# Attention and experts on one core: the softmax shift reaches the queries by a VectorE transposition and transfers

**Trace summary.** How to read it: one execution, slowest core, us unless ns; L and a number is a source line. 1 busy time by engine, 2 the same in 40 slices (tenths; PEclk the granted TensorE clock), 3 DMA queues, 4 the chain that set the end, 5 groups by cost and what they waited for, 6 DMA issues and landing times.

```text
span 801.9 us, 12764 instructions
## 1 busy us (share of the span) xinstructions
PE 767.9 (96%) x4736; PEld 309.5 (39%) x4774; DVE 683.3 (85%) x810; ACT 608.2 (76%) x1196; POOL 137.8 (17%) x257
## 2 busy tenths in 40 slices
PE   9999999999999999999999999999999999999986
PEld 4463333333333333334433333334433333333443
DVE  8869999999999899897799899897799989899236
ACT  5538888888888787886688788786688878788762
POOL 5561112000001112013011112004011110104012
PEclk9979999999999999999999999999999999999999
DMA  9623400000002000020001000020001000011020
GB/s 347 244 85 106 135 21 20 21 21 20 20 19 57 14 18 20 20 73 21 18 24 54 24 20 21 20 74 21 9 26 50 29 14 14 14 31 50 11 63 13
DMA packets 16995, 37.78 MB, mean 47 GB/s; under 512 B 3486, under 2 KB 3870, under 8 KB 15774
## 3 DMA queue, kind: packets, MB, share of 16 engines
q1 hardware_dynamic: 16502, 35.85, 13.5%
q10 hardware_dynamic: 432, 1.13, 0.4%
HBM read 23.47 MB, written 13.62 MB: 46 GB/s over the span
## 4 chain that ended last, share of the span: by engine, by line
PE 81%; DVE 10%; ACT 5%; issue 2%; POOL 1%; DMA 1%; DVEq 0%; ACTq 0%; POOLq 0%
PE XB L686 29%; PE EB L660 28%; PE MB L639 15%; DVE TOPS L1229 6%; ACT PR L1030 3%; PE EB L726 2%; ACT QP L990 2%; PE EB L671 1%; PE MB L739 1%; PE XB L561 1%; POOL MBC L1460 1%; DMA XG<-x 1%; DVE XG L1391 1%; DVE PR L1186 1%; PE EB L512 0%
## 5 line engine op out<-in xcount | busy, mean ns | idle before, releaser
L1229 DVE TENSOR_REDUCE TOPS<-MB 128x2 f32<-128x1024 f32 x512 | 605.4, 1220 | 79.8 <-PE MB L639 77.3
L1030 ACT ACTIVATE PR<-EB 128x512 f32<-128x512 f32 x1024 | 535.0, 602 | 102.9 <-PE EB L660 99.5
L686 PE MATMUL XB<-PR,VV 128*16 128x512 f32 x2048 | 269.2, 597 | 0.7 <-ACT PR L1030 0.7
L660 PE MATMUL EB<-QP,KR 36*128 36x512 f32 x768 | 234.7, 477 | 11.9 <-ACT PR L1030 10.9
L660 PEld LDWEIGHTS EB<-QP,KR 36*128 36x128 f32 x768 | 100.1, 183 | 189.1 <-ACT PR L1030 179.3
L639 PE MATMUL MB<-KR,QP 33*128 33x512 f32 x768 | 142.4, 431 | 2.5 <-DVE TOPS L1229 1.8
L1475 POOL TENSOR_TENSOR SHIFT<-NEGMAX,ZERO 128x8 bf16<-128x8 f32 x32 | 7.3, 229 | 577.3 <-DVE NEGMAX L1236 577.3
L639 PEld LDWEIGHTS MB<-KR,QP 33*128 33x128 f32 x768 | 72.6, 185 | 50.5 <-DVE TOPS L1229 48.5
L660 PE MATMUL EB<-QP,K 36*128 36x512 f32 x256 | 79.5, 477 | 3.9 <-ACT PR L1030 3.9
L660 PEld LDWEIGHTS EB<-QP,K 36*128 36x128 f32 x256 | 35.2, 186 | 65.4 <-ACT PR L1030 63.5
L686 PEld LDWEIGHTS XB<-PR,VV 128*16 128x16 f32 x2048 | 33.4, 94 | 63.7 <-ACT PR L1030 43.4
(11 more groups left out here) (187 smaller groups left out, 374.6 us busy)
## 6 DMA issues: line engine op xcount, KB each, us to landing
attn_sums<-AS SPq DMA_DIRECT2D x31, 256.0 KB
QP<-q_parts SPq DMA_DIRECT2D x124, 32.0 KB
KR<-k_parts SPq DMA_DIRECT2D x24, 128.0 KB
MBC<-masks SPq DMA_DIRECT2D x3, 1024.0 KB, 5.0
EARLY<-rope SPq DMA_DIRECT2D x4, 512.0 KB, 9.0
EARLY<-w_up SPq DMA_DIRECT2D x1, 2048.0 KB, 13.8
EARLY<-w_down SPq DMA_DIRECT2D x1, 2048.0 KB, 18.8
k_parts<-PART SPq DMA_DIRECT2D x4, 512.0 KB, 4.5
```

The source lines that it names most:

```text
L660: nc.tensor.matmul(bank, keys(v % NP)[at, tile * P:(tile + 1) * P], QP[at, v % NP, :], start=True, stop=True).then_inc(ring_full, 1)
L686: mm = nc.tensor.matmul(XB[32 * j:32 * j + VW, :], VV[:, q, 2 * s + e, col:col + VW], PR[:, s % 2, j, :], start=(s == 0), stop=(s == STEPS ...
L1030: nc.scalar.activation(PR[:, s % 2, j, :], bank, ACT.Exp, scale=SCALE).then_inc(ring_taken, 1)
L1229: nc.vector.tensor_reduce(TOPS[:, w % 2, :, t, n], MB[:, 2 * (f % 2):2 * (f % 2) + 2, :], AX.X, ALU.max).then_inc(max_taken, 1)
```

**Old kernel.**

- time, median of 3 runs: 803.78 us (800.54 to 984.11)
- the profiled execution: time, span: 803.72 us, 801.9 us
- granted TensorE clock, mean: 0.991
- busy: TensorE / VectorE / ScalarE / GpSimd: 96% / 85% / 76% / 17%
- chain that ended last: TensorE / VectorE / ScalarE: 81% / 10% / 5%

**Reference program.**

```python
q, k = _rope(q, k)
scores = jnp.einsum('bhnd,bhmd->bhnm', q, k) / jnp.sqrt(jnp.asarray(d, x.dtype))
attn = jax.nn.softmax(scores, axis=-1)
out = jnp.einsum('bhnm,bhmd->bhnd', attn, v)
...
x = x + ga * attention(h)
h = _layernorm(x, axis=-1) * (1 + cb) + sb
x = x + gb * experts(h)        # top 2 of 8: up to 512, down to 128
```

**Change tried.** The shift of unit 0 goes the old way. For the others VectorE makes the negated maximum a second time, rounded to the format of the queries, into a tile HILO, GpSimd subtracts to get the remainder, and VectorE transposes both in blocks of 32 by 32 into TURNED. Four transfers a unit then write two shift rows into each half of QP. So that a row of TURNED comes out in the order of the queries, the fills of units 1 to 31 read every fourth query as weights. The fills run three steps ahead instead of two; the last step of each unit keeps one product whose result nobody reads, and the first steps of unit 0 get one each. In the preparation two fills, the split and three expert products change places; loads of later keys and queries are issued within the first units. The scores of units 1 to 31 contract over 35 rows instead of 36.

```diff
-LEAD = 2
+LEAD = 3
-K_SCORE = PROD + SHIFT_PARTS
+K_FIRST = PROD + SHIFT_PARTS
+K_SCORE = PROD + 3
+BLOCK = 32
...
-    if s == SHIFT_STEP and v + 1 < UNITS:
-        return "shift", v + 1
...
+            def load_shift(w):
+
+                sp.wait_ge(turned, w)
+                for a in range(2):
+                    for part in range(2):
+                        r = HALF * a + PROD + 1 + part
+                        sp.dma_start(QP[r:r + 1, w % NP, :].bitcast(F32).rearrange("x (b n) -> x b n", n=P),
+                                     TURNED[2 * part + a:P:BLOCK, w % 2, :]).then_inc(shift_in[w % 2], 16)
...
+            load_shift(1)
+            wait_saved(PROJ)
             for v in range(1, UNITS):
                 c, r = behind(v)
+                if v in (1, 2, 3, 4):
...
+                    k_ones(v + 3)
+                    load_k(v + 3)
+                if v in (1, 2, 3):
+                    load_q(v + 4)
...
+                if v + 1 < UNITS:
+                    load_shift(v + 1)
...
-                    mm = nc.tensor.matmul(MB[:, 2 * (f % 2) + a, :], QP[at, p, t * P:(t + 1) * P],
+                    queries = QP[at, p, t * P:(t + 1) * P] if w == 0 else QP[at, p, t:CW:TPC]
+                    mm = nc.tensor.matmul(MB[:, 2 * (f % 2) + a, :], queries,
                                           keys(p)[at, n * CW:(n + 1) * CW], start=True, stop=True)
...
-                if s == 0 and j == 0:
+                if v == 0 and s == 0 and j == 0:
                     pe.wait_ge(ring_taken, ring.place["shift", v] + 1)
-                    pe.wait_ge(odd_shift, v + 1)
+                    pe.wait_ge(odd_shift, 1)
+                elif s == 0 and j == 0:
+                    pe.wait_ge(shift_in[v % 2], 64 * ((v + 1) // 2))
...
+                if (v, s) == (0, 0):
+                    for j in range(3):
+                        score(v, s, j)
+                    fold_expert(5)
+                    fill(f)
+                    fold_expert(6)
+                    fill(f + 1)
+                    fold_expert(7)
+                    return
                 score(v, s, 0)
                 if f < FILLS * UNITS:
                     fill(f)
                     fill(f + 1)
-                if item_at(v, s) and item_at(v, s)[0] != "y":
+                if item_at(v, s) and item_at(v, s)[0] != "y" or s == STEPS - 1 and v + 1 < UNITS:
+                    keep_clock(bank_free(("score", v, s, 1)), 1)
+                if v == 0 and s < 4:
                     keep_clock(bank_free(("score", v, s, 1)), 1)
...
-            shift_rows(0)
             fill(18)
+            shift_rows()
             fold_expert(3)
             fill(19)
             fold_expert(4)
+            fill(20)
+            fill(21)
...
                 nc.vector.tensor_reduce(NEGMAX[:, w % 2, :], TOPS[:, w % 2, :, :, :].rearrange("p a t n -> p (a t) n"), AX.X, ALU.max,
                                         negate=True).then_inc(negmax_done, 1)
+                if w >= 1:
...
+                    nc.vector.tensor_reduce(HILO[:, w % 2, :, 0:2].rearrange("p t a -> p a t"), TOPS[:, w % 2, :, :, :], AX.X, ALU.max,
+                                            negate=True).then_inc(max_hi, 1)
+
+            def turn(w):
+
+                dve.wait_ge(max_hi, w)
+                dve.wait_ge(max_lo, w)
+                if w >= 3:
+                    dve.wait_ge(shift_in[w % 2], 64 * ((w - 1) // 2))
+                nc.vector.transpose(TURNED[:, w % 2, :].rearrange("p (r t) -> p t r", t=TPC),
+                                    HILO[:, w % 2, :, :].bitcast(F32)).then_inc(turned, 1)
...
-                    if i == 2 * SHIFT_STEP:
-                        odd_shift_out(v + 1)
                     f = FILLS * (v + 1) + i + 2 * LEAD
                     if f < FILLS * UNITS:
                         top_of(f)
                         if (f + 1) % FILLS == 0:
                             negmax(f // FILLS)
+                    if i == FILLS - 2 * LEAD:
+                        turn(v + 1)
...
+            def low_part(w):
+
+                pool.wait_ge(negmax_done, w + 1)
+                pool.wait_ge(max_hi, w)
+                nc.gpsimd.tensor_tensor(HILO[:, w % 2, :, 2:4].rearrange("p t a -> p a t"),
+                                        NEGMAX[:, w % 2, :].rearrange("p (a t) -> p a t", a=2),
+                                        HILO[:, w % 2, :, 0:2].bitcast(F32).rearrange("p t a -> p a t"), ALU.subtract).then_inc(max_lo, 1)
```

More of the change, by code:

```diff
@@ L137, in add @@
         self.order.append(key)
-SHIFT_STEP = 7
 def build(nc, x, weights, rope, fills, w_up, w_down, out):
@@ L188, in build @@
         IDB = sb("IDB", [P, P], BF16)
+        HILO = sb("HILO", [P, 2, TPC, BLOCK], F32R)
+        TURNED = sb("TURNED", [P, 2, TPC * BLOCK])
         TOPS = sb("TOPS", [P, 2, 2, TPC, NCH])
@@ L192, in build @@
         NEGMAX = sb("NEGMAX", [P, 2, 2 * TPC])
-        REST = sb("REST", [P, 2, 2, 2 * TPC])
-        SHIFT = sb("SHIFT", [P, 2, TPC, 2, HALF], BF16)
+        REST = sb("REST", [P, 2, 2 * TPC])
+        SHIFT = sb("SHIFT", [P, TPC, 2, HALF], BF16)
         ZERO = sb("ZERO", [P, 2 * TPC])
@@ L255, in build @@
             sem, ("max_full", "max_taken", "negmax_done", "split_op", "shift_split"))
-        odd_shift = sem("odd_shift")
+        odd_shift, hilo_cleared, max_hi, max_lo, turned = map(sem, ("odd_shift", "hilo_cleared", "max_hi", "max_lo", "turned"))
+        shift_in = [sem(f"shift_in{n}") for n in range(2)]
         ring_full, ring_taken, pv_step, sums_out, sums_saved = map(
@@ L393, in _ @@
             save_parts(NCH + 1)
+            sp.wait_ge(we_mm, 2)
+            k_ones(3)
+            load_k(3)
             load_q(4)
[L395 to L399, removed]
             for i in range(NCH + 2, PROJ):
                 save_parts(i)
[L402 to L406, removed]
             def save_sums(v):
@@ L449, in store @@
                 sp.dma_start(ot[:, chunk_tiles(c), :], XG[:, chunk_tiles(c), :]).then_inc(out_saved, 16)
+            load_shift(1)
+            wait_saved(PROJ)
             for v in range(1, UNITS):
                 c, r = behind(v)
+                if v in (1, 2, 3, 4):
+                    if v == 3:
+                        sp.wait_ge(pool_rope, PROJ - DVE_PROJ)
+                    k_ones(v + 3)
+                    load_k(v + 3)
+                if v in (1, 2, 3):
+                    load_q(v + 4)
                 if c >= 0 and r == FEW_FROM[0]:
@@ L584, in keep_awake @@
             def keep_awake(products):
-                zeros = SHIFT[:, :, :, :, :].rearrange("p s t a r -> p (s t a r)")
+                zeros = SHIFT[:, :, :, :].rearrange("p t a r -> p (t a r)")
                 for _ in range(products):
@@ L654, in score @@
                 tile = 2 * s + e
-                at = slice(HALF * a, HALF * a + K_SCORE)
-                if s == 0 and j == 0:
+                at = slice(HALF * a, HALF * a + (K_SCORE if v else K_FIRST))
+                if v == 0 and s == 0 and j == 0:
                     pe.wait_ge(ring_taken, ring.place["shift", v] + 1)
-                    pe.wait_ge(odd_shift, v + 1)
+                    pe.wait_ge(odd_shift, 1)
+                elif s == 0 and j == 0:
+                    pe.wait_ge(shift_in[v % 2], 64 * ((v + 1) // 2))
                 bank = bank_free(("score", v, s, j))
@@ L661, in score, with shift_rows @@
                                  start=True, stop=True).then_inc(ring_full, 1)
[L663 to L669, removed]
+            def shift_rows():
+                pe.wait_ge(shift_split, 1)
+                pe.wait_ge(ident_b, 1)
+                pe.wait_ge(q_biased, 2 * (PROJ - DVE_PROJ))
+                bank = bank_free(("shift", 0))
                 for t in range(TPC):
-                    mm = nc.tensor.matmul(bank[:, t * P:(t + 1) * P], SHIFT[:, w % 2, t, :, :].rearrange("p a r -> p (a r)"),
+                    mm = nc.tensor.matmul(bank[:, t * P:(t + 1) * P], SHIFT[:, t, :, :].rearrange("p a r -> p (a r)"),
                                           IDB[:, :], start=True, stop=True)
@@ L744, in item @@
             def item(name, n):
-                if name == "shift":
-                    shift_rows(n)
                 if name == "wo":
@@ L776, in step @@
                     score(v, s, j)
[L777 to L781, removed]
+                weigh(*step_before(v, s))
             pe.wait_ge(ht_done, NCH)
@@ L984, in full, with shift_out @@
                 return EB[:, ring.bank[key], :]
[L986 to L990, removed]
+            def shift_out():
+                bank = full(("shift", 0))
+                act.wait_ge(max_full, FILLS)
+                nc.scalar.copy(QP[PROD:PROD + SHIFT_PARTS, 0, :], bank[PROD:PROD + SHIFT_PARTS, :]).then_inc(ring_taken, 1)
             act.wait_ge(pick_cleared, 1)
@@ L1067, in item @@
             def item(name, n):
-                if name == "shift":
-                    shift_out(n)
                 if name == "wo":
```

(54 more changed lines are left out.)

**Forecast.** In a unit's steps TensorE, ScalarE and VectorE were taken to hold each other. From 803.8 us, 17.7 us went with the shift item and 6.2 us came back for VectorE: 792.3, say 792.5 us, between 785 and 805.

**After the run.** Run time went down by 1.0%.

The changed kernel takes 793.23 us (median of 4 executions, 792.96 to 793.37); the kernel before, run beside it, 802.16 us (median of 4, 799.49 to 984.11). The ratio is 0.9898, 95% interval 0.9869 to 0.9926. Two single executions, the one of 984.11 us and one of 918.07 us in the fourth experiment, ran in a slower state of the chip; the medians include them, the ratios do not. The profiled execution took 793.21 us with a span of 791.3 us, 10.6 us less than before, at a mean granted clock of 0.997.

The account below looks back on a forecast made before the run.

Parts of the forecast that it names:

- The item's price: Last step of each unit: four products and ScalarE's eviction for the shift cost 0.57 us; 31 units save 17.7 us.
- the unread product fits: Last step of each unit: the product stays without cost, as TensorE's weight load waits 0.29 us for ScalarE anyway.
- 0.2 us a unit for VectorE: Between two maxima: second reduction 0.19 us, transposition 0.2 to 0.3 us, partly hidden; 6.2 us lost in all.
- The transfers: Between transposition and first score: four transfers need 1.2 us to issue, over 5 us are left, so no wait.
- The preparation: Ahead of the units: two more fills, and one step without fills at the end, roughly cancel against an earlier split.
- the sum: Whole kernel: 803.8 - 17.7 + 6.2 = 792.3, say 792.5 us.
- The way to a slower kernel: Maxima's weights read with stride four: 0.19 us exposed in each of 256 steps adds 49 us, about 841 us; slower: 0.10.

Follow-up runs that it names:

- the fourth experiment: The changed kernel with the split of unit 0 back behind the last rotation and the four shift products back ahead of their fill; 793.84 us.

**Why the total was right and two of its terms were wrong.**

The measured gain has two causes. The first lies in the units: taking the shift item off TensorE, ScalarE and VectorE was worth about 0.55 us a unit, of which the unread product, now exposed, took back 0.30; the last step went from 3.15 to 2.90 us, and the units from first to last weighing product took 7.3 us less (9.3 us in their last steps, 2.1 us of it lost in other steps). The second lies in the preparation, before the units: TensorE's clock stayed at 2.4 GHz in the changed kernel, where it had been at 1.2 GHz for 10.2 us in the profiled execution of the kernel before, and the first weighing product came 3.3 us earlier. Only 14 of 33 executions of the kernel before are as slow as that one. Against its faster ones, near 799.7 us, the gain is about 6.5 us, and there it comes from the units alone.

- **The item's price held.** 0.57 us was read from one unit, as the last step's excess over an ordinary step. With item and product both gone the last step took 2.60 us, against 3.15 before. With the product alone taken out of the kernel before, the step fell by only 0.05 us, so the price was the item's, not the product's.
- **The step that failed: "the unread product fits".** The forecast let it fall into the 0.29 us for which TensorE waits for ScalarE ahead of its last score. It cost 0.30 us in each unit. The changed kernel without that product took 784.23 us, 9.0 us less, with the last step at 2.60 us. In the kernel before it had been free for another reason: ScalarE's eviction of the shift held up the exponentials, the second of the scores behind the product started 0.30 us after the first when the product was removed, and the product fitted into that gap. The eviction went with the item. Part of the room that the forecast counted on went to the change itself: the fills' weights, read with a stride of four elements, load in 0.31 us instead of 0.19, so the wait ahead of the last score shrank from 0.29 to 0.17 us. With the weights contiguous again, which adds the shift to the wrong queries but leaves the work the same, the product's step took 2.77 us instead of 2.90.
- **The second step that failed: 0.2 us a unit for VectorE.** It does more work there, a second reduction of 0.18 us and a transposition of 0.44 us (estimated at 0.2 to 0.3), and the next fill's weights wait 0.37 us for it instead of 0.17. But that step stays at 2.59 us. The two last scores of a step read different halves of the partitions, and when the first of them is late both start together, 0.43 us for the two instead of 0.62. Taking the product away while this work stayed gave ordinary steps (2.60 us), so VectorE's price was nil, not 6.2 us.
- **The transfers** were not waited for, as forecast, though four take 2.22 us to issue and not 1.2.
- **The preparation** was said to cancel out. Against the profiled execution of the kernel before it gave 3.3 us, and all of that is the clock: in the kernel before without the unread product of its last steps, which has the same preparation, the clock stayed up in the profiled execution and the first weighing product came at 58.05 us, against 62.47 with the clock down and 59.18 in the changed kernel. With the clock up in both, then, the new preparation costs 1.1 us, and the forecast that it cancels out missed by that much. What keeps the clock up is only in part known. With the whole old order put back into the changed kernel all 12 executions took 797.06 to 799.02 us, 4 to 6 us more than the changed kernel, with the clock down for 6.8 us in the profiled one. It is not the unread products in the first steps: in the changed kernel the first of them comes at 58.4 us, and with the old order the clock fell at 54.8 us. Putting back only the place of the split cost 0.6 us and left the clock up in the profiled execution, but in only three executions near 793.8 us. That points to the new order of the first step, with the expert products between the fills; it was not put back alone, so the cause stays open. Nor is the fall ruled out: with contiguous weights and the new order one of four executions took 791.48 us at a mean granted clock of 0.991, where the others took about 788 us.
- **So the sum was right by compensation, and in part by luck.** It had 17.7 us gained and 6.2 us lost to VectorE, 11.5 us in all. Measured, the units gave 7.3 us, as the product took about 9 us, and the preparation gave 3.3 us, 10.6 us in all. The sum started from 803.8 us, an execution with the clock down; started from the faster ones, near 799.7 us, it would have come to about 788 us, 5 us under the measured time.
- **The way to a slower kernel** was the strided weight load, at 49 us if 0.19 us were exposed in each step. The load did grow, by 0.12 us, but stayed hidden in ordinary steps, which took 2.59 us with the old load and with the new one.

**What to carry to other kernels.**

When an item leaves a step, whatever was hidden behind the item's waits comes out: price every piece that stays (here a product nobody reads) against the step as it will be, not as it was, and try the kernel without it. An engine that is late by less than the slack of the chain behind it costs nothing; look for what the chain does with the delay before adding it to the sum. And where a kernel's executions form two groups, look at the granted clock of a short stretch in a profile of each before trusting a difference of that size.

**What the runs showed of the hardware.**

- A weight load of 33 x 128 words took 185 ns from neighbouring words and 307 ns with a stride of four words (16 bytes); nothing else in the load differed. The Trainium skill, "SBUF — State Buffer", section "Door 1: The DMA port swizzle", says that the memory has 16-byte lines and that an access that crosses to a new line pays for it; the 307 ns fit that. The same passage of the Trainium skill puts the free stride for fp32 at 4 elements; here a stride of 4 cost 0.12 us a load, and the measurement decides.
- The time and the mean clock of one kernel fell into two groups, the kernel before at about 799.7 and 804 us. In a profile of the slower group the clock was down from 50.8 to 61.0 us (0.50), and in one of the faster group, of a kernel with the same preparation, it was up there (1.00), though TensorE had waited for the split for 1.38 and 1.37 us ahead of it. The Trainium skill, "TensorE: Matmul & The Clock Gate", section "Part 1: The HAM clock gate", says of the start of a kernel that the number of products run at the lower clock varies from run to run; here it varied some 50 us behind the start.
- A transposition of 128 x 128 words in blocks of 32 took 428 ns on VectorE, 2.4 times the 0.18 us of a reduction of 128 x 32.
